# Rounding the first part of q and k on ScalarE straight out of PSUM, and normalizing on ScalarE in the second projection

**Profile.** How to read it: one execution, slowest core, us unless ns; L and a number is a source line. 1 busy time by engine, 2 the same in 40 slices (tenths; PEclk the granted TensorE clock), 3 DMA queues, 4 the chain that set the end, 5 groups by cost and what they waited for, 6 DMA issues and landing times. The chain is left out here.

```text
span 4734.2 us, 86241 instructions
## 1 busy us (share of the span) xinstructions
PE 4272.2 (90%) x30186; PEld 2258.8 (48%) x30186; DVE 3376.5 (71%) x7298; ACT 2923.3 (62%) x5538; POOL 1418.5 (30%) x1696
## 2 busy tenths in 40 slices
PE   7699999999999999977797869999999999975991
PEld 4355555555555555546565433333333333355661
DVE  6577777777777777737124769999999999945223
ACT  3267777777777777755111218888888888854110
POOL 4444444444444444416003742000000000025005
PEclk9789999999999999988898979999999999987996
DMA  6888888888888888835554762222222222233555
GB/s 199 245 273 266 272 264 268 271 271 269 263 267 270 268 271 272 263 105 184 160 178 135 261 192 57 66 69 70 69 62 70 68 68 63 53 133 114 170 179 153
DMA packets 597660, 846.55 MB, mean 179 GB/s; under 512 B 67895, under 2 KB 477487, under 8 KB 597272
## 3 DMA queue, kind: packets, MB, share of 16 engines
q1 hardware_dynamic: 582776, 805.84, 56.0%
q0 software_dynamic: 12288, 32.80, 2.2%
q10 hardware_dynamic: 2208, 2.90, 0.3%
HBM read 466.57 MB, written 375.41 MB: 178 GB/s over the span
## 5 line engine op out<-in xcount | busy, mean ns | idle before, releaser
L942 ACT ACTIVATE Aa_probs<-Aa_pE 128x512 f32<-128x512 f32 x2048 | 1120.1, 604 | 445.9 <-PE Aa_pE L760 400.3
L864 DVE TENSOR_REDUCE Ba_nm<-Ba_pM 128x1 f32<-128x1024 f32 x1024 | 1236.7, 1222 | 82.1 <-PE Ba_pM L783 74.3
L942 ACT ACTIVATE Ba_probs<-Ba_pE 128x512 f32<-128x512 f32 x2048 | 1112.8, 596 | 162.7 <-PE Ba_pE L737 52.3
L867 DVE TENSOR_REDUCE Aa_mpart<-Aa_pM 128x1 f32<-128x512 f32 x1024 | 704.9, 688 | 399.8 <-PE Aa_pM L795 388.1
L795 PE MATMUL Aa_pM<-attend_k,attend_q 62*128 62x512 f32 (+3 forms) x2688 | 838.3, 396 | 3.5 <-DVE Aa_mpart L874 2.0
L783 PE MATMUL Ba_pM<-attend_k,attend_q 62*128 62x512 f32 x2048 | 759.6, 452 | 26.8 <-DMA attend_q<-q_parts 23.0
L737 PE MATMUL Ba_pE<-attend_q,attend_k 64*128 64x512 f32 x2048 | 749.6, 445 | 0.0
L823 PE MATMUL Ba_pO<-Ba_probs,Ba_vals 128*32 128x256 f32 x8192 | 656.1, 392 | 40.4 <-ACT Ba_probs L942 40.4
L745 PE MATMUL Aa_pE<-attend_q,attend_k 64*128 64x512 f32 (+3 forms) x2048 | 649.0, 376 | 4.4 <-DMA attend_q<-maxima 2.7
L745 PEld LDWEIGHTS Aa_pE<-attend_q,attend_k 64*128 64x128 f32 x2048 | 336.6, 185 | 509.3 <-ACT Aa_probs L942 493.0
L823 PE MATMUL Aa_pO<-Aa_probs,Aa_vals 128*32 128x512 f32 x4096 | 546.0, 605 | 9.6 <-ACT Aa_probs L942 6.9
(11 more groups left out here) (244 smaller groups left out, 4977.4 us busy)
## 6 DMA issues: line engine op xcount, KB each, us to landing
Aa_bias<-relative_rows SPq DMA_DIRECT2D x512, 384.0 KB, 5.7
relative_rows<-Aa_relsb SPq DMA_DIRECT2D x512, 382.0 KB, 5.5
attend_q<-q_parts SPq DMA_DIRECT2D x768, 64.0 KB, 2.9
attend_k<-ka_parts SPq DMA_DIRECT2D x186, 128.0 KB, 5.9
attend_k<-kb_parts SPq DMA_DIRECT2D x186, 128.0 KB, 4.6
q_parts<-Ap_parts SPq DMA_DIRECT2D x32, 512.0 KB, 3.4
attended<-Aa_osb SPq DMA_DIRECT2D x64, 256.0 KB, 6.4
vb<-Bp_vs SPq DMA_DIRECT2D x32, 512.0 KB, 3.5
```

What stands on the lines that cost most here:

```text
L864: nc.vector.reduce_max(nm[:, u % 2, at:at + 1], both, AX.X, negate=True).then_inc(s["max_free"], 1)
L867: nc.vector.reduce_max(mpart[:, u % 2, at, 0:1], first, AX.X).then_inc(s["max_free"], 1)
L942: nc.scalar.activation(probs[:, g % 2, HEADS[n], :], pE[:, at_ring["s", g, n] % RING, :], ACT.Exp).then_inc(s["pe_free"], 1)
```

**Timings so far.**

| | before |
|---|---|
| median of 3 runs | 4733.94 us (4731.19 to 4735.86) |
| the profiled execution | 4735.95 us, span 4734.2 us |
| TensorE busy over the span | 4272.2 us (90%) |
| VectorE busy | 3376.5 us (71%) |
| ScalarE busy | 2923.3 us (62%) |
| GpSimd busy | 1418.5 us (30%) |
| granted TensorE clock, mean | 0.948 |
| projection A, 50 to 100 us | TensorE 46.16 us busy, clock 1.00, DMA share 0.91 |
| projection B, 2600 to 2650 us | TensorE 42.62 us busy, VectorE 39.05 us, clock 0.93, DMA share 0.71 |

**Task.**

```python
x = x + attn_a(layernorm(x), Wq, Wk, Wv, Wo, E)   # 16 heads, 4 groups for k and v, q * 0.25, no biases on q, k, v
x = x + ffn(layernorm(x), ...)                     # x + expert output * gate
x = x + attn_b(layernorm(x), wq, bq, wk, bk, wv, bv, wo, bo)   # 16 heads, scores * 0.25
x = x + ffn(layernorm(x), ...)

def layernorm(x):  return (x - mean(x)) / sqrt(var(x) + 1e-5)
q = layernorm(x) @ wq.T + bq      # k and v in the same way
```

**Change tried.** In both projections `full` is gone. ScalarE reads the product in PSUM, adds the bias and writes the rounded part 0; VectorE reads the same product, adds the bias and subtracts part 0. GpSimd has no part in this any more. Where two tensors come of one product (k in A), VectorE starts when ScalarE has rounded both. The factor 0.25 of q goes into the turned weights (`load_transposed` and the later weights multiply by a factor while they copy). In B, VectorE makes the mean's shift, -mean/std, and ScalarE normalizes with it, four activations per chunk ahead of its other steps; gate and addition become one operation per 128 rows; and the lists of VectorE and ScalarE are unrolled there instead of looped (`loop=A`).

```diff
     nc.vector.wait_ge(s["dev"], k + 1)
     nc.vector.reciprocal(rstd[:, 2, :], rstd[:, 1, :]).then_inc(s["rec"], 1)
     nc.vector.wait_ge(s["rec"], k + 1)
+    if xn is None:
+        nc.vector.scalar_tensor_tensor(out=rstd[:, 0, :], in0=mv[:, :, 0], scalar=-1.0, in1=rstd[:, 2, :],
+                                       op0=ALU.mult, op1=ALU.mult).then_inc(s["shift"], 1)
+        return
     for t in range(CT):
         last = nc.vector.tensor_scalar(xn[:, t, :], xc[:, t, :], mv[:, t, 0:1], rstd[:, 2, t:t + 1],
                                        ALU.subtract, ALU.mult)
...
-            tensors = [(0, P, 0.25, None), (1, P, 0.25, None), (2, nk, 1.0, 0), (2, nk, 1.0, 1)]
+            tensors = [(0, P, None), (1, P, None), (2, nk, 0), (2, nk, 1)]
         else:
-            tensors = [(0, P, 0.25, 0), (1, P, 0.25, 1), (2, P, 1.0, 2), (3, P, 1.0, 3)]
+            tensors = [(0, P, 0), (1, P, 1), (2, P, 2), (3, P, 3)]
         products = [(wqT, 0, P), (wqT, P, P)] + ([(wkT, 0, nk)] if A else [(wkT, 0, P), (wkT, P, P)])
         xin = sb("xin", [P, 2, CT, D]) if A else None
...
                         wait_apart(dve, s, moved[half * CT + t], before + 16 * (b + 1))
-                    nc.vector.tensor_tensor(yt[:, half, :, :], yt[:, half, :, :], gate[:, bass.ds(c * CT, CT)]
-                                            .unsqueeze(2).broadcast_to([P, CT, D]), ALU.mult).then_inc(s["scaled"], 1)
-                    wait_apart(dve, s, s["scaled"], c + 1)
-                    rows = X[:, bass.ds(c * CT, CT), :]
-                    nc.vector.tensor_tensor(rows, rows, yt[:, half, :, :], ALU.add).then_inc(s["combined"], 1)
+                    for t in range(CT):
+                        row = X[:, c * CT + t, :]
+                        last = nc.vector.scalar_tensor_tensor(out=row, in0=yt[:, half, t, :], scalar=gate[:, c * CT + t:c * CT + t + 1],
+                                                              in1=row, op0=ALU.mult, op1=ALU.add)
...
-                        xc = X[:, bass.ds(c * CT, CT), :]
+                        xc = X[:, c * CT:(c + 1) * CT, :]
                         dve.wait_ge(s["combined"], c + 1)
+                        wait(dve, s["xn_ready"], c)
                     wait_apart(dve, s, s["turned"], c - 1)
-                    normalize_steps(nc, s, xc, stats, mv, rstd, xn[:, half, :, :], c)
+                    normalize_steps(nc, s, xc, stats, mv, rstd, xn[:, half, :, :] if A else None, c)
...
-                    for m, (prod, rows, scale, col) in enumerate(tensors):
-                        dve.wait_ge(s["mm"], len(products) * c + (prod + 1))
-                        wait(dve, s["r1"], M * c + (m + 1 - M))
-                        nc.vector.tensor_scalar(full[0:rows, m, :], pR[prod][0:rows, :], scale,
-                                                0.0 if col is None else bcol[0:rows, col:col + 1],
-                                                ALU.mult, ALU.add).then_inc(s["qf"], 1)
+                    for m, (prod, rows, col) in enumerate(tensors):
+
+                        dve.wait_ge(s["q1"], M * c + (M if A and m > 1 else m + 1))
+                        first, second = parts[0:rows, m, 0, :].bitcast(F32), parts[0:rows, m, 1, :]
+                        if col is None:
+                            last = nc.vector.tensor_tensor(second, pR[prod][0:rows, :], first, ALU.subtract)
+                        else:
+                            last = nc.vector.scalar_tensor_tensor(out=second, in0=pR[prod][0:rows, :], scalar=bcol[0:rows, col:col + 1],
+                                                                  in1=first, op0=ALU.add, op1=ALU.subtract)
+                        last.then_inc(s["r1"], 1)
 
                 bias_columns(dve)
-                chunks(dve, [(1, norm), (0, split)] + ([] if A else [(2, combine_chunk)]))
+                chunks(dve, [(1, norm), (0, split)] + ([] if A else [(2, combine_chunk)]), loop=A)
 
             @block.scalar
...
                 def first_parts(first, past):
                     def step(c, half, b):
                         for m in range(first, past):
-                            rows = tensors[m][1]
-                            act.wait_ge(s["qf"], M * c + (m + 1))
+                            prod, rows, col = tensors[m]
+                            act.wait_ge(s["mm"], len(products) * c + (prod + 1))
                             wait(act, s["parts_out"][m], (2 * b + half) * (32 if A and m > 1 else 16))
-                            nc.scalar.copy(parts[0:rows, m, 0, :], full[0:rows, m, :]).then_inc(s["q1"], 1)
+                            if col is None:
+                                last = nc.scalar.copy(parts[0:rows, m, 0, :], pR[prod][0:rows, :])
+                            else:
+                                last = nc.scalar.activation(parts[0:rows, m, 0, :], pR[prod][0:rows, :], ACT.Identity,
+                                                            bias=bcol[0:rows, col:col + 1])
+                            last.then_inc(s["q1"], 1)
                     return step
 
+                def normalize(c, half, b):
+                    act.wait_ge(s["shift"], c + 1)
+                    wait(act, s["turned"], c - 1)
+                    for t in range(CT):
+                        last = nc.scalar.activation(xn[:, half, t, :], X[:, c * CT + t, :], ACT.Identity,
+                                                    bias=rstd[:, 0, t:t + 1], scale=rstd[:, 2, t:t + 1])
+                    last.then_inc(s["xn_ready"], 1)
+
...
-                chunks(act, [(1, root), (0, first_parts(0, 2)), (1, copy), (0, first_parts(2, M))])
+                act.wait_ge(s["bias_col"], 1)
+                chunks(act, [(1, root)] + ([] if A else [(1, normalize)])
+                       + [(0, first_parts(0, 2)), (1, copy), (0, first_parts(2, M))], loop=A)
...
-                def split(c, half, b):
-                    for m, (prod, rows, scale, col) in enumerate(tensors):
-                        pool.wait_ge(s["q1"], M * c + (m + 1))
-                        nc.gpsimd.tensor_tensor(parts[0:rows, m, 1, :], full[0:rows, m, :],
-                                                parts[0:rows, m, 0, :].bitcast(F32), ALU.subtract).then_inc(s["r1"], 1)
-
...
-                    chunks(pool, [(0, split)])
                     pool.wait_ge(s["preset"], 1)
                 else:
-
-                    chunks(pool, [(2, gather), (0, split)], loop=False)
+                    chunks(pool, [(2, gather)], loop=False)
...
-                        wait(pe, s["qf"], M * c)
+                        wait(pe, s["r1"], M * c)
```

More of the change, by code:

```diff
@@ L93, in load_transposed @@
         pt = ctx.enter_context(nc.psum_tensor(f"{kind}_w_pt", [P, 2, 4, P], F32))
-        jobs = [(k, a) for k, (w, _, _) in enumerate(weights) for a in range(-(-w.shape[0] // P))]
+        jobs = [(k, a) for k, (w, _, _, _) in enumerate(weights) for a in range(-(-w.shape[0] // P))]
         with nc.Block() as block:
@@ L97, in _ @@
             def _(sp):
-                for k, (w, _, _) in enumerate(weights):
+                for k, (w, _, _, _) in enumerate(weights):
                     rows = min(P, w.shape[0])
@@ L117, in _ @@
                 for n, (k, a) in enumerate(jobs):
-                    w, out, view = weights[k]
+                    w, out, view, factor = weights[k]
                     rows = min(P, w.shape[0])
@@ L122, in _ @@
                         dst, src = view(out[:, half, a * rows:(a + 1) * rows], pt[:, n % 2, half, 0:rows])
-                        last = nc.vector.tensor_copy(dst, src)
+                        last = nc.vector.tensor_scalar(dst, src, factor, None, ALU.mult)
                     last.then_inc(s["w_copied"], 1)
@@ L175, in project @@
     cols = V.shape[4]
-    s, give_back = semaphores(nc, "w_in bias_in stat var dev rec xn_ready turned xt_ready mm v_mm q1 qf r1"
-                   " v_ready bias_row bias_mm bias_col ones passed scaled combined"
+    s, give_back = semaphores(nc, "w_in bias_in stat var dev rec shift xn_ready turned xt_ready mm v_mm q1 r1"
+                   " v_ready bias_row bias_mm bias_col ones passed combined"
                    " raw_in raw_turned raw_copied e_copied e_diff e_high e_low e_placed preset", x_in=2, parts_out=4, v_out=2)
@@ L188, in project @@
             wqT, wkT, wvT = sb("wqT", [P, 2, D]), sb("wkT", [P, 2, nk]), sb("wvT", [P, 2, nv])
-            load_transposed(nc, kind, [(w["q"], wqT, by_width), (w["k"], wkT, by_half_width),
-                                       (w["v"], wvT, as_is)], ident)
+            load_transposed(nc, kind, [(w["q"], wqT, by_width, 0.25), (w["k"], wkT, by_half_width, 1.0),
+                                       (w["v"], wvT, as_is, 1.0)], ident)
             later, rel, qs, ks = ahead
@@ L208, in project @@
         parts = sb("parts", [P, 4, 2, CHUNK], F32R)
-        full = sb("full", [P, 4, CHUNK])
         HPG = heads // G
@@ L293, in store @@
```

(33 more changed lines are left out.)

**Outcome.** About level: a run takes 0.28% less time than it did.

The changed kernel takes 4722.16 us (median of 10 runs, 4718.49 to 4735.39) against 4734.31 us before (10 runs, 4731.19 to 4747.39). The ratio is 0.9972, with a 95% interval of 0.9962 to 0.9983: faster by 0.28%.

What follows compares the result with a forecast made beforehand. The prediction took each projection's loop from norm through turn and products of k to VectorE's PSUM reads as the bound. A's +9 us and B's -16 us made -7 us, about 4727 us, range 4708 to 4742 us.

Steps and rivals of the forecast that it cites:

- The chain of each projection: Both projections: the loop of norm, turn, products of k and VectorE's way out of PSUM counts; price what enters or leaves.
- Gate and addition, -2.7 us per chunk: Projection B's loop: 4.5 us of gate and addition become four fused operations taking 1.8 us, so 2.7 us go.
- an undisturbed VectorE: Projection B: with a steadier TensorE clock, named as what could bring 4710 us; no separate size.
- Normalization of B on ScalarE, +1.1 us per chunk: Projection B's loop: VectorE's 1.43 us step becomes four activations, about 2.2 us overlapped, plus 0.3 us shift and handoff.
- The last rounding of k in B: Projection B's loop: it adds half of 1.20 us, +0.7 us per chunk with its handoff.
- B in all, -16 us: Projection B: net -0.9 us for 14 chunks, -13 us, and -3 us at the start and the end.
- at the start and the end: Projection B, outside its 14 chunks: -3 us.
- A steadier TensorE clock: Projection B: with an undisturbed VectorE, named as what could bring 4710 us; no separate size.
- Projection A (ahead of the first attention), +9 us: Roundings of k enter A's loop: 0.7 us net for 14 chunks, +10 us, and -1 us at the end.
- The end of A: End of projection A: GpSimd's last subtraction is gone, -1 us.
- The sum, -7 us, 4727 us: Whole kernel: projection A's +9 us and projection B's -16 us together, about 4727 us.
- The slower side: ScalarE's queue becomes B's loop and eats its gain, while A pays all of its 1.3 us: about 4750 us.

**Why the prediction was right in its sign and its range, and where its terms were off.**

The kernel became 12 us faster, 4722.16 for 4734.31 us. The main cause of the gain: in projection B (ahead of the second attention), multiplying the expert outputs by the gate and adding them to X takes VectorE less time in its chain. It had taken 2.32 + 1.97 us and a gap in the chunk shown, and takes 1.67 us. Most of that is not the fusion of the two operations. With the two operations put back into the changed kernel they took 1.22 us each; with the kernel before, its lists of VectorE and ScalarE in B merely unrolled, they stayed at 2.23 and 2.17 us. What differs is GpSimd, which subtracted beside them before and has no subtractions after. The kernel before shows it in itself, here in the timelines of VectorE and GpSimd, first without and then with subtractions:

```profile
2559.80 1.21 DVE L346 TENSOR_TENSOR Bp_yt<-Bp_yt,gate 128x1024 f32<-128x1024 f32 x1
2561.05 1.23 DVE L350 TENSOR_TENSOR X<-X,Bp_yt 128x1024 f32<-128x1024 f32 x1
...
2620.18 2.32 DVE L346 TENSOR_TENSOR Bp_yt<-Bp_yt,gate 128x1024 f32<-128x1024 f32 x1
...
2617.68 5.94 POOL L431 TENSOR_TENSOR Bp_parts<-Bp_full,Bp_parts 128x512 fp32r<-128x512 f32 x4 [2.23 <-ACT Bp_parts L406]
```

The four operations of its first two chunks, which run before GpSimd's first subtraction in B, take 1.21 to 1.23 us. The other 28 each have a subtraction beside at least a part of them, and take 1.38 to 2.32 us. With four subtractions per chunk given back to GpSimd in the changed kernel, the fused operations took 1.89 us in place of 1.67 us, though only 0.4 us of a subtraction lay beside them. The Trainium skill, SBUF — State Buffer, section "Who interferes with whom", says that a VectorE instruction with two SBUF inputs contends with a GpSimd instruction that reads SBUF; the traces agree, with 1.22 us alone and medians of 2.0 to 2.3 us beside it.

Point by point:

- **The chain of each projection: right.** The prediction took the loop of norm, turn, products of k and their way out of PSUM as what counts, and priced what enters and leaves it. The chunk of B went from 14.18 us (norms at 2610.83 and 2625.01 us) to 12.48 us while the products of k stayed at 3.60 us. TensorE, VectorE and ScalarE were all below their full time in it (22.86, 16.28 and 11.62 us busy in 25 us after).
- **Gate and addition, -2.7 us per chunk: sized low, and half explained.** From the start of the multiplication to the next norm it was 4.83 us (2620.18 to 2625.01), with two gaps that the prediction counted in part, and is 1.70 us (2621.86 to 2623.56): -3.1 us. The prediction's sum booked the whole to the fusion; an undisturbed VectorE stood in it only as a reason why the time could come out lower, without a price. The stretch was still 4.47 us in the kernel before with B unrolled (2621.42 to 2625.89 us), and 2.50 us with the two operations in the changed kernel, without GpSimd's subtractions (2613.22 to 2615.72 us): some 0.4 us of the gain were gaps of the loop, 2.0 us GpSimd's, and the fusion is 0.8 us, 11.8 us over B as measured. The four fused operations were put at 1.8 us, from 0.485 us each called the most; that is the median of the row it came from, whose maximum is 0.539 us. They took 1.67 us, since they overlap.
- **Normalization of B on ScalarE, +1.1 us per chunk: the sign right, the size too large.** From norm to turn it takes 4.83 us (2611.08 to 2615.91) against 4.11 us before (2610.83 to 2614.94): +0.7 us. Put back on VectorE in the changed kernel, B was 9.2 us shorter and the kernel took 4712.64 us.
- **The last rounding of k in B, which ScalarE now makes ahead of VectorE, +0.7 us per chunk: right.** From the end of TensorE's product to the end of VectorE's operation it is 1.51 us (2620.44 to 2621.95) against 0.79 us (2619.47 to 2620.26).
- **B in all, -16 us: this step failed, by its size.** The three terms make -1.7 us per chunk and not -0.9 us, mostly because GpSimd's part in gate and addition was not priced and the normalization was priced too high. Over B's loop -24.8 us were measured, where the sum had -13, and -2.5 us at the start and the end, where it had -3: -27.3 us. A steadier TensorE clock, also named as a reason for a lower time, has a share: before, four of the 13 chunks from 2581.91 to 2767.85 us ran at 0.88 to 0.89 and took 14.70 to 14.94 us, the others at 1.00 took 13.90 to 14.22 us; after, the clock is 1.00 from 2600 to 2750 us and each chunk takes 12.48 us. That is about 3 us of the 24.8, an estimate from these chunks.
- **Projection A (ahead of the first attention), +9 us: this step failed too, on the other side.** ScalarE's roundings of k entered the chain as forecast, and at full clock the chunk grew from 9.13 us (the average from 100.74 to 164.65 us before) to 9.73 us, close to the 0.7 us forecast. What was left out is TensorE's clock: TensorE now waits 0.93 us per chunk for VectorE's last operation, and in four of the 13 chunks from 47.65 to 179.00 us the granted clock was 0.84 and the chunk took 11.0 us, about 5 us in all. The loop grew by 11.9 us where the sum had 10; without the clock it would have been some 7 us. The end of A, forecast at -1 us, became 0.9 us longer; no run shows why. With the old rounding back in A alone, the length of its loop returned from 152.9 to 140.3 us and the clock to 1.00. That it is the wait that lowers the clock is argued.
- **The sum, -7 us, 4727 us:** 4722.16 us was measured, 12 us less than before. The two misses, about 11 us too little gain in B and 4 to 6 us too little loss in A, partly cancel, so part of the nearness of the sum is luck. The slower side that was named, ScalarE's queue becoming the loop of B, did not come.

Left open: why one chunk of A keeps the clock and the next does not, with the same wait in both; how the 2.0 to 2.3 us come about inside one operation; and how much of A's loss would go if VectorE started on k's first tensor while ScalarE rounds the second out of the same product, which no run tried.

**What to carry to other kernels.**

Before pricing a slow VectorE operation by its shape, compare its minimum with its median: 1.21 against 2.27 us for the multiplication by the gate said that something beside it, here GpSimd's subtractions, was the cost, and here taking GpSimd's work away paid more than fusing (2.0 against 0.8 us per chunk). Moving work to an engine that is idle helps only if the work does not stand in the loop: ScalarE's roundings and normalization had room, but each sits between TensorE and the next norm, and with the old rounding in A, or the normalization of B on VectorE, the kernel took 4715.82 and 4712.64 us in place of 4722.16 us. And look at the granted clock when a short wait comes in front of TensorE: with 0.93 us of it in every chunk of A, four of 13 chunks ran at 0.84 and took 1.3 us longer than the others.

**What the runs showed of the hardware that was not expected.**

- A VectorE cast of 128 x 16 took 14.81 us in one execution and 15.46 us in another, against 0.175 us, while GpSimd added 128 x 1024 tiles back to back (about 2.35 us each). The first ended at 2859.17 us and GpSimd's last addition at 2859.15 us, so it stood through some six of them. The Trainium skill, SBUF — State Buffer, section "Who interferes with whom", counts a cast among the operations that can take the port pair shared with GpSimd, and says that the second to issue blocks until the first finishes; here the wait went beyond one instruction. That it is this port is argued from the times, not shown by a run. In the other traces the longest of these casts took 0.56 to 1.33 us. One kernel's runs spread over up to 20 us, 4706.89 to 4727.10 us with the old rounding in A; that this stall is the reason is not shown.
- A fused operation that reads one input from PSUM and one from SBUF was not touched by GpSimd: 0.75 us with a subtraction beside it (2613.03 and 2613.08 us, four subtractions per chunk given back to GpSimd), as without. The same section of the Trainium skill says so of a VectorE instruction with at most one SBUF input outside the 2-port perf modes; the trace agrees.
- TensorE's clock in A: 1.00 in nine and 0.84 in four of 13 chunks of the same work and the same wait of about 0.93 us, with 3.70 or 5.40 us for the same eight products.
